# Scores from one fused projection, and a routing shared between VectorE and GpSimd

## The diff under test

The keys' projection goes. The two weights are multiplied once, at the start, into one matrix (`fuse`), the queries are projected by it, and the scores are taken against the context itself. What the keys' bias adds to all scores of a row enters only the maximum, as `q_shift`, from products of one column (`shift`). The loop of TensorE over the batches is unrolled. In the routing of the first mixture GpSimd multiplies the one-hot tensor with the similarity rows, and takes 5 of 16 tiles (`TD = 11` stay on VectorE) of the two large passes of the dispatch; sums over experts or choices become trees of additions, except VectorE's sum into the slots. The order of TensorE's and ScalarE's work on logits and second choices is another, the maximum of the mask moves behind the first mixture, and dummy products (`warm`) stand ahead of the lists and behind them. The diff, cut to its core:

```diff
-        qT, kT, C = (qkv[:, k * TB * L:(k + 1) * TB * L].rearrange("p (j l) -> p j l", j=TB) for k in (0, 1, 3))
+        qT, C = (qkv[:, k * TB * L:(k + 1) * TB * L].rearrange("p (j l) -> p j l", j=TB) for k in (0, 3))
+        WQK = qkv[:, TB * L:TB * L + TB * S].rearrange("p (d e) -> p d e", d=TB)
+        WN = big[:, QT * L:QT * L + 2 * TB * S].rearrange("p (w e d) -> p w e d", w=2, e=TB)
...
             pool.wait_ge(mask_ok, 1)
             pool.tensor_scalar(madd, mmul, 1e30, -1e30, ALU.mult, ALU.add).then_inc(mask_ok, 1)
+
+            def primary(ap):
+
+                return ap.unsqueeze(2).to_broadcast([P, 4, PRIM, E0])
+
+            for q in range(4):
+                ts = slice(4 * q, 4 * q + 4)
+                pool.wait_ge(hot_ok, q + 1)
+                pool.wait_ge(similar_ok, q + 1)
+                for j in range(4):
+                    n = 4 * q + j
+                    if n > 2:
+                        pool.wait_ge(cand_ok, n - 2)
...
+                    pool.tensor_tensor(wide4[n % 3], primary(simr_sb[q][:, :, j, :]), hot[:, ts, 0:PRIM, :],
+                                       ALU.mult).then_inc(product_ok, 1)
+
+            pool.wait_ge(fw_ok, 1)
+            pool.tensor_tensor(wr, hr, fw[:, rest, :].unsqueeze(3).to_broadcast([P, n, TOPK, E0]), ALU.mult).then_inc(rest_ok, 1)
+            for k, half in enumerate((4, 2)):
+                pool.wait_ge(rest_ok, k + 1)
+                pool.tensor_tensor(wr[:, :, 0:half, :], wr[:, :, 0:half, :], wr[:, :, half:2 * half, :], ALU.add).then_inc(rest_ok, 1)
...
+            pool.wait_ge(rest_ok, 3)
+            pool.tensor_tensor(comb[:, rest, :], wr[:, :, 0, :], wr[:, :, 1, :], ALU.add).then_inc(rest_ok, 1)
+
+            pool.wait_ge(rest_ok, 4)
+            pool.wait_ge(gp_ok, 1)
+            pool.tensor_tensor(wr, hr, gp[:, rest, :].unsqueeze(2).to_broadcast([P, n, TOPK, E0]), ALU.mult).then_inc(rest_ok, 1)
+            for k in range(4):
+                half = E0 >> k + 1
+            pool.wait_ge(rest_ok, 9)
+            pool.tensor_tensor(slot[:, rest, :], wr[:, :, :, 0], wr[:, :, :, 1], ALU.add).then_inc(rest_ok, 1)
             def experts(M, m, width, rows, dest, gmax, before_adds=None, pairs=False):
...
-            def project(n, order=range(4)):
-                for k, j in enumerate(order):
-                    act.wait_ge(qk_mm, at(n, 4, k + 1))
-                    dst, b = (qT, 0) if j < 2 else (kT, 1)
-                    act.activation(dst[:, j % 2, :], bank[j][:], ACT.Identity,
-                                   bias=WB[:, b, j % 2:j % 2 + 1]).then_inc(act_attn1, 1)
+            def project(n):
+                for j in range(TB):
+                    act.wait_ge(qk_mm, at(n, 3, j + 1))
+                    act.activation(qT[:, j, :], bank[j][:], ACT.Identity, bias=fused[:, 2 + j:3 + j]).then_inc(act_attn1, 1)
+                act.wait_ge(qk_mm, at(n, 3, 3))
+                act.activation(q_shift[:], bank[3][:, 0:QT], ACT.Identity, bias=fused[:, 4:5]).then_inc(act_attn1, 1)
...
-            project(0, (2, 3, 0, 1))
+            for w in range(2):
+                act.wait_ge(fused_mm, w + 1)
+                act.activation(WN[:, w], bank[4 + w][:].rearrange("p (e d) -> p e d", e=TB), ACT.Copy).then_inc(fused_ok, 1)
+            act.wait_ge(fused_mm, 3)
+            act.activation(WQK, bank[6][:].rearrange("p (d e) -> p d e", d=TB), ACT.Copy).then_inc(fused_ok, 1)
+            act.wait_ge(fused_mm, 4)
+            act.activation(fused[:], bank[7][:, 0:5], ACT.Copy).then_inc(fused_ok, 1)
+            act.wait_ge(fused_ok, 4)
+            project(0)
...
-                    if m == 0 and q > 1:
-                        second_choices(q - 2)
+                    if m == 0 and q:
+                        four_logits(q - 1)
                     for t in range(4 * q, 4 * q + 4):
                         tile(t)
+                        if t == 11 and m == 0:
+                            second_choices(0)
+                        if t == 13 and m == 0:
+                            similarities(0)
                     if after:
                         four_logits(q)
                         after(q)
-                    elif q:
-                        four_logits(q - 1)
-                    if m == 0 and q > 1:
-                        similarities(q - 2)
...
+            def fuse():
+
+                for w in range(2):
+                    for e in range(TB):
+                        for d in range(TB):
+                            at_col = e * S + d * P
+                            mm = pe.transpose(bank[4 + w][:, at_col:at_col + P], W[:, w, d, e * P:(e + 1) * P], ident[:])
+                    mm.then_inc(fused_mm, 1)
+                pe.wait_ge(fused_ok, 2)
+                for d in range(TB):
+                    for e in range(TB):
+                        mm = pe.matmul(bank[6][:, d * S:(d + 1) * S], WN[:, 0, e, d * P:(d + 1) * P], WN[:, 1, e, :],
+                                       start=(e == 0), stop=(e == TB - 1))
+                mm.then_inc(fused_mm, 1)
+                for k in range(2):
                     for d in range(TB):
-                        rhs = XL[:, bass.ds(n * TB + d, 1), :] if w == 0 else C[:, d, :]
-                        mm = pe.matmul(bank[j][:], W[:, w, d, e * P:(e + 1) * P], rhs,
+                        for e in range(TB):
+                            pe.matmul(bank[7][:, 2 * k + d:2 * k + d + 1], WN[:, k, e, d * P:(d + 1) * P],
+                                      WB[:, 1 - k, e:e + 1], start=(e == 0), stop=(e == TB - 1))
+                for e in range(TB):
+                    mm = pe.matmul(bank[7][:, 4:5], WB[:, 0, e:e + 1].to_broadcast([P, P]), WB[:, 1, e:e + 1],
+                                   start=(e == 0), stop=(e == TB - 1))
+                mm.then_inc(fused_mm, 1)
+
+            def project(n):
+
+                for e in range(TB):
+                    for d in range(TB):
+                        rhs = XL[:, n * TB + d, :]
+                        mm = pe.matmul(bank[e][:], WQK[:, d, e * P:(e + 1) * P], rhs,
                                        start=(d == 0), stop=(d == TB - 1))
                     mm.then_inc(qk_mm, 1)
...
+            def shift(n):
+
+                for j in range(QT):
+                    for d in range(TB):
+                        tile = XL[:, n * TB + d, j * P:(j + 1) * P]
+                        mm = pe.matmul(bank[3][:, j:j + 1], tile, fused[:, d:d + 1], start=(d == 0), stop=(d == TB - 1))
+                mm.then_inc(qk_mm, 1)
...
                     for e in range(TB):
-                        mm = pe.matmul(bank[4 + j][:], qT[:, e, j * P:(j + 1) * P], kT[:, e, :],
+                        mm = pe.matmul(bank[4 + j][:], qT[:, e, j * P:(j + 1) * P], C[:, e, :],
                                        start=(e == 0), stop=(e == TB - 1))
                     mm.then_inc(scores_mm, 1)
...
-            project(0, (2, 3, 0, 1))
+            fuse()
+            pe.wait_ge(fused_ok, 4)
+            pe.wait_ge(xl_ready, 2)
+            project(0)
+            shift(0)
             values(0)
             scores(0, True)
-            with pe.Fori(0, NB - 1) as i:
+            for i in range(NB - 1):
                 pe.wait_ge(dve_attn1, at(i, 6, 6))
-                pe.wait_ge(act_attn1, at(i, 10, 6))
-                project(i + 1, range(3))
+                pe.wait_ge(act_attn1, at(i, 9, 5))
+                pe.wait_ge(xl_ready, at(i, 2, 4))
+                project(i + 1)
                 transposes(i)
-                project(i + 1, [3])
-                pe.wait_ge(act_attn1, at(i, 10, 10 + 2))
+                shift(i + 1)
+                pe.wait_ge(act_attn1, at(i, 9, 9 + 2))
                 apply(i)
                 values(i + 1)
                 scores(i + 1, False)
             transposes(NB - 1)
             pe.wait_ge(dve_attn1, 6 * NB)
-            pe.wait_ge(act_attn1, 10 * NB)
+            pe.wait_ge(act_attn1, 9 * NB)
             apply(NB - 1)
             def transpose_tile(dst, src, done):
...
+                            back(q - 1)
+                        if m == 0 and t == 11:
+                            second_choices(0)
+                        if m == 0 and t == 13:
+                            similarities(0)
+                    if m and q:
                         back(q - 1)
                     logits(q)
-                    if m == 0 and q:
-                        second_choices(q - 1)
...
             pe.wait_ge(const_ok, 23)
             pe.wait_ge(dve_attn1, 6 * NB + 6)
             tile_logits(0, E0, gate0_sb, lambda t: XL[:, t, :], normed1_ok, lambda q: XT2[:, q % 2])
-            similarities(2)
-            second_choices(3)
-            similarities(3)
+            for q in range(1, 4):
+                second_choices(q)
+                similarities(q)
+
+            def warm(n):
...
@@ -1020,9 +1115,11 @@
             positions(0, E0)
             table(0, E0, G0)
             lists_edge(0, G0, True)
```

(132 more changed lines are left out.)

## The program it belongs to

```python
# first attention, x normed along the last axis (N, D, L = 8, 256, 512)
q = jnp.einsum('ndl,ed->nle', X1, QW) + Qb
k = jnp.einsum('ndl,ed->nle', X2, KW) + Kb
v = jnp.einsum('ndl,ed->nle', X2, VW) + Vb
attn = jax.nn.softmax(jnp.einsum('nqd,nkd->nqk', q, k), axis=-1)
H = jnp.einsum('nqk,nkd->nqd', attn, v)
# routing of the first mixture (E = 32, K = 8, Ssel = 4, THRESHOLD = 0.5), per token
router_probs = softmax(x @ gate_weight.T)
router_top_value, router_indices = jax.lax.top_k(router_probs, K)
prim, sec = router_indices[:, :Ssel], router_indices[:, Ssel:]
sim_cand = sim[sec[:, :, None], prim[:, None, :]]
best_sim, best_i = jnp.max(sim_cand, axis=-1), jnp.argmax(sim_cand, axis=-1)
new_sec = jnp.where(best_sim < THRESHOLD, sec, prim[best_i])
combine = jnp.sum(one_hot(concat([prim, new_sec]), E) * routing_weights[..., None], axis=1)
# then, over the experts: y = y + (silu(g) * u) @ wd.T * combine[:, e]
```

## The kernel as it stood

| What | Value |
|---|---|
| Time, median of 3 runs | 1171.46 us (1169.29 to 1171.48) |
| Time of the profiled execution | 1166.9 us |
| Its span | 1165.2 us |
| Mean granted TensorE clock | 0.928 |
| TensorE busy | 1027.0 us (88%) |
| VectorE busy | 503.9 us (43%) |
| GpSimd busy | 411.5 us (35%) |
| ScalarE busy | 313.4 us (27%) |

### One profiled run, no edit

How to read it: one execution, slowest core, us unless ns; L and a number is a source line. 1 busy time by engine, 2 the same in 40 slices (tenths; PEclk the granted TensorE clock), 3 DMA queues, 4 the chain that set the end, 5 groups by cost and what they waited for, 6 DMA issues and landing times.

```text
span 1165.2 us, 16819 instructions
## 1 busy us (share of the span) xinstructions
PE 1027.0 (88%) x3807; PEld 579.0 (50%) x3809; DVE 503.9 (43%) x1322; ACT 313.4 (27%) x678; POOL 411.5 (35%) x326
## 2 busy tenths in 40 slices
PE   6999999771297999999999999659989999989995
PEld 3555555351143555555555555346545444656663
DVE  5444443679851333333333333246652320435443
ACT  4222222231042232222222222133333212222221
POOL 2000120100002455555564655454170114455653
PEclk9999999885556999999999999969989999999998
DMA  9101111130002667788796877462232023576673
GB/s 301 37 36 36 36 36 45 60 112 1 9 0 81 160 167 195 188 222 208 191 221 168 201 190 198 86 244 109 90 128 91 36 109 141 114 171 148 140 142 49
DMA packets 65468, 142.76 MB, mean 123 GB/s; under 512 B 16279, under 2 KB 16407, under 8 KB 64928
## 3 DMA queue, kind: packets, MB, share of 16 engines
q0 software_dynamic: 25984, 51.56, 23.5%
q1 hardware_dynamic: 38896, 90.36, 22.8%
q10 hardware_dynamic: 560, 0.53, 0.1%
HBM read 105.63 MB, written 47.51 MB: 131 GB/s over the span
## 4 chain that ended last, share of the span: by engine, by line
PE 69%; DMA 13%; DVE 7%; issue 5%; ACT 2%; POOLq 1%; POOL 1%; DVEq 1%; SPq 0%; ACTq 0%
PE bank L1083 15%; PE bank L883 5%; PE bank L848 5%; PE bank L1214 5%; PE bank L1204 5%; PE bank L867 5%; DMA x_d<-XL,si 4%; DMA x_d<-Y,si 4%; PE bank L1034 4%; PE bank L1043 4%; PE bank L911 4%; PE bank L1016 3%; PE bank L1157 3%; PE bank L1175 2%; PE bank L856 2%
## 5 line engine op out<-in xcount | busy, mean ns | idle before, releaser
L1083 PE MATMUL bank<-wbuf,XE 128*128 x640 | 223.0, 492 | 1.7 <-ACT XE L723 1.0
L1083 PEld LDWEIGHTS bank<-wbuf,XE 128*128 128x128 f32 x640 | 116.5, 192 | 67.1 <-issue 4.4
L1593 DVE TENSOR_TENSOR hm<-bank,sg 128x192 f32<-128x192 f32 x80 | 28.6, 357 | 153.0 <-ACT sg L762 153.0
L532 POOL DMA_INDIRECT x_d<-Y,si x40 | 64.1, 1602 | 83.4 <-DMA x_d<-XL,si 29.2
L762 ACT ACTIVATE sg<-bank 128x192 f32<-128x192 f32 x80 | 26.4, 330 | 238.8 <-PE bank L1083 238.7
L532 POOL DMA_INDIRECT x_d<-XL,si x40 | 64.0, 1600 | 64.3 <-DVE Y L1596 18.4
L1043 PE MATMUL bank<-wbuf,hT 128*128 x160 | 82.1, 595 | 0.7 <-issue 0.7
L723 ACT ACTIVATE XE<-bank 128x512 f32<-128x512 f32 x116 | 68.7, 592 | 20.1 <-PE bank L911 11.9
L1083 PE MATMUL bank<-cbuf,XE 128*128 x288 | 69.0, 383 | 2.6 <-ACT XE L723 2.6
L1034 PE MATMUL bank<-cbuf,hT 128*128 x144 | 69.4, 606 | 1.6 <-issue 1.6
L487 POOL TENSOR_TENSOR X<-X,vbg 128x512 f32 x16 | 16.7, 1061 | 150.3 <-DVE XL L1261 143.0
(11 more groups left out here) (246 smaller groups left out, 1679.1 us busy)
## 6 DMA issues: line engine op xcount, KB each, us to landing
wbuf<-w_up SPq DMA_DIRECT2D x32, 768.0 KB, 6.1
cbuf<-w SPq DMA_DIRECT2D x16, 512.0 KB, 4.7
wbuf<-w_down SPq DMA_DIRECT2D x32, 192.0 KB
wbuf<-w_down SPq DMA_DIRECT2D x32, 128.0 KB
x_d<-X SPq DMA_DIRECT2D x8, 512.0 KB, 2.8
rows_d<-XL SPq DMA_DIRECT2D x4, 1024.0 KB, 6.5
cbuf<-ctx_t SPq DMA_DIRECT2D x8, 512.0 KB, 4.1
cbuf<-ctx SPq DMA_DIRECT2D x8, 512.0 KB, 3.4
```

The source lines that it names most:

```text
L532: pool.indirect_dma_start(out=dest, out_offset=bass.IndirectOffsetOnAxis(ap=si[b][:, 0:1], axis=0), in_=Y[b][:], in_offset=None, bounds_ch ...
L1083: mm = pe.matmul(bank[1][:, 0:width], XE[:, c, :], place(wu, e, c), start=(c == 0), stop=(c == KC - 1))
```

## Measured

Run time went down by 1.3%.

The changed kernel takes 1154.56 us (median of 4 runs, 1149.75 to 1156.74), the kernel before in the same session 1170.38 us (1166.93 to 1171.48): a ratio of 0.9869, with a 95% interval from 0.9844 to 0.9895. It is 15.8 us faster; the forecast was 37 us.

A forecast was written before the change was run, and what follows sets the result against it. TensorE was taken as the limit in the first attention, VectorE in the routing. Attention -4, routing -15, dispatch -8, lists -8 and first expert tiles -2 us sum to -37 us, so 1135 us, range 1120 to 1152.

The forecast's parts named there:

- The attention: First attention: dropping the keys' projection gives back 14 us over eight batches, fusing the weights costs 10 us; -4 us.
- The products on GpSimd: Routing: the 16 similarity products leave VectorE for GpSimd and overlap with the reductions that stay; 11 us of the -15 us.
- The other 4 us of the term: Routing: TensorE no longer waits for the second choices ahead of the logits; 4 us of the -15 us.
- The dispatch: Dispatch: tree on 11 of 16 tiles replaces the strided reduction, three other large passes lose five sixteenths each; -8 us.
- The lists: Routing's lists on TensorE: dummy products ahead may raise the clock from 1.2 GHz, expected to fall again; -8 us.
- The first expert tiles: Behind the lists: dummy products let the first expert tiles run at 2.4 GHz; -2 us.

## Review

### Why the forecast was right in direction and too large

**Main cause.** The 15.8 us come, as far as the runs tell, from the smaller terms of a forecast of 37 us. Three of its steps missed by 25 us together, by the stretches of the traces: GpSimd's help with the products of the similarities and with the dispatch, and a faster clock for the lists. With both of GpSimd's new tasks given back to VectorE, and all else of the change kept, the kernel took 1153.98 us, 0.9878 of the time before (0.9828 to 0.9927), against 0.9869 (0.9844 to 0.9895) for the whole change: GpSimd's help gives no gain that can be measured. The attention's part alone gave none either (a ratio of 1.0003, 0.9982 to 1.0025). What is left, by difference, is the new order of the logits and second choices, the tree of additions in place of the strided reduction, and the warm clock of the first expert tile. In the trace of the run without GpSimd's help these three show, against the trace before (start us, us, what; before, then that run):

```profile
251.35 0.68 DVE L1398 TENSOR_TENSOR W<-Y,big 128x512 f32<-128x512 f32 x1
287.20 4.43 DVE XL L1441
298.78 0.44 DVE chosen L1445
365.06 5.17 PE bank L1083 x8
```

```profile
244.25 0.70 DVE W L1460
279.90 4.43 DVE XL L1506
288.67 0.44 DVE chosen L1513
354.55 2.86 PE bank L1147 x8
```

The order: the first product of the similarities begins 20.3 us behind the attention's end (223.95 us) instead of 24.0 us (227.40 us). The tree: from the start of the first large pass to the chosen experts it takes 8.8 us instead of 11.6 us. The clock: the first eight products of an expert tile take 2.86 us instead of 5.17 us, and the stretch from the lists' end to the first Silu 10.5 us instead of 13.2 us. These three are 9.2 us of the 12.3 us between the two spans; the attention ends 3.5 us sooner in this trace, and the part behind the first Silu is 0.5 us longer. They are read from the traces; no run timed each of them by itself.

**The attention, forecast -4 us.** The trace has the forecast's size: its end moves from 227.4 to 223.4 us, with 1.85 us for a batch of the shift where 2.2 us were put, and 9.1 us for the fusing where 10 us were put. But with the attention's part alone the kernel took 1167.13 us against 1168.03 us, a ratio of 1.0003 (0.9982 to 1.0025). The step that a lead at the attention's end arrives whole at the kernel's end is not borne out; where all of it goes was not found.

**The products on GpSimd, forecast -11 us of the -15.** This step failed. It let GpSimd make the 16 products at 1.06 us each beside VectorE, and took their 0.68 us each off VectorE's chain. GpSimd took 1.39 us on the mean of the first eight and 1.45 us of the last, and VectorE waited for it or was slowed: a cast that took 0.18 us and a one-hot tensor that took 1.23 us stand at 1.22 and 2.22 us while GpSimd multiplies. From the first product to the best similarity it is 30.8 us before, 30.6 us with the products back on VectorE, and 29.5 to 30.1 us in the five traces with GpSimd: some 1 us, not 11. The other 4 us of the term, for the new order, are there: the first product begins 18.7 to 20.4 us behind the attention's end in all seven traces with the new order, 24.0 us before, and 25.0 us with the attention's part alone. The maximum of the mask, which the change moves out of this stretch, is not behind it: before, VectorE had ended that work and waited another 0.26 us for TensorE.

```profile
238.30 0.29 DVE L1373 COPY lg<-bank 128x128 f32<-128x128 f32 x1 [0.26 <-PE bank L941]
```

**The dispatch, forecast -8 us.** In the traces its two stretches, from the best similarity to the chosen experts and from there to the slots, lost 1.6 us, from 32.7 to 31.1 us. The tree costs about what was put when VectorE runs alone (2.8 us for 11 tiles is 4.1 us for 16; 4.3 us were measured): from the last weights to the chosen experts 8.8 us with all 16 tiles on VectorE, 11.6 us before. The step that failed is that a share on another engine takes its share of the time off. Beside each other, GpSimd's product took 5.25 us and VectorE's tree 5.79 us; with VectorE held back until GpSimd had ended, they took 2.34 and 2.55 us. Side by side the whole came to 10.5 us, one behind the other to 11.9 us, and without GpSimd to 8.8 us.

The Trainium skill, in GPSIMD Engine Reference, Specifications, says that GpSimd shares its SBUF interfaces with VectorE and contends with its instructions that have two SBUF inputs or a 2-port mode. These runs agree: VectorE's additions of two tensors are slowed from 2.55 to 5.79 us, its reductions beside GpSimd keep their 0.69 us. In which mode the slowed cast ran, no run shows. The runs add that the loser differs: VectorE's first pass of 2816 elements, also of two inputs, began 0.04 us ahead of GpSimd's product and kept its 3.09 us, and GpSimd's product paid. It took 2.9 us more than alone, about the time of that pass, as if it had waited for its end.

**The lists, forecast -8 us.** Nothing came: 37.9 us before and after. The step that failed took the clock for the limit, because TensorE was busy without a gap at 1.2 GHz; the clock did not set the pace. With 16 dummy products instead of 6 the clock stood at 2.4 GHz when the lists began, and the first 36 products took 0.299 us each all the same. With the columns of the moving operand laid side by side instead of 16 bytes apart a product took 0.164 us, at 1.2 GHz, and the lists 31.6 us; the kernel took 1147.51 us, which the interval does not tell from the changed kernel's time. So a TensorE that the profile shows as busy may be held up by how its operands lie.

The Trainium skill, in SBUF — State Buffer, in its paragraph on cachelines under Door 1, says that memory is read in lines of 16 bytes and each step to a new line costs. The run with the columns side by side agrees, 0.164 us a product against 0.296 us.

**The first expert tiles, forecast -2 us.** Right: from the end of the lists to the first Silu 11.3 us instead of 13.2 us, though the five dummy products themselves take 6.8 us there. The seven traces with dummy products behind the lists have 10.5 to 12.6 us, the two without 13.2 and 13.5 us.

**What stays open.** The stretches up to the first Silu sum to 12.2 us, the two profiled spans differ by 10.2 us, the medians by 15.8 us. The profiled execution of before is among the quick ones of its kernel (1166.9 us), that of after is the slowest of its four. Between executions the long part behind the first Silu spreads most: it took 792.3 to 799.5 us in the nine traces, though the change hardly touches it. What makes it longer or shorter was not found, and the last 3.6 us of the 15.8 us stay unplaced.

### What to carry to other kernels

Before work is handed from VectorE to GpSimd, price both engines as they run beside each other, on the same kind of operands: here, with five sixteenths of the first large pass and its tree on GpSimd, the pair took 10.5 us, and VectorE alone needed 8.8 us. Before a clock is blamed for a slow TensorE stretch, divide the time of a product by its columns and compare with a product whose columns lie side by side at the same clock (here 1.8 against 1.0 ns a column); a gap points to how the operands lie in memory. And where one engine's queue waits for another in a fixed order, a new order can be worth more than moving the work (here some 4 us against 1 us).

### What the hardware showed that was not expected

- A list product of 162 columns in steps of 16 bytes takes 0.296 us at 1.2 GHz and 0.299 us where the clock is 2.4 GHz at the start; side by side it takes 0.164 us at 1.2 GHz.
- VectorE writes the one-hot tensor of 1296 f16 elements in 0.83 us where the broadcast operand has different numbers along the last axis, and in 1.50 us where one number is repeated along it.
- GpSimd and VectorE side by side on additions and products in SBUF finish little sooner (10.5 us) than one after the other (11.9 us): in the two cases read here the later instruction ends about its own time behind the other's end (2.20 us for a product that takes 2.34 us alone, 1.48 us for an addition that takes 1.63 us).
